# Another order of TensorE's work in a software-pipelined decoder kernel

## What was changed

TensorE's list of calls in `step` is put in a new order; no call is added or left out. X_ORDER keeps its sequence (it is only wrapped anew), and the lists of VectorE, ScalarE, GpSimd and the DMA queue keep theirs (the other edits there merge or split `if`s). `a` is true for all but the last pair, `turn` for all but the last two, `f` for all but the first.

```diff
@@ -734,110 +732,108 @@
                 if a:
                     a_product(q + 1, 1, 1, 3, xb)
                 b_turn_ctx(q, 1, xb)
+                b_turn_ctx(q, 2, xb)
                 if a:
                     a_product(q + 1, 1, 2, 0, xb)
-                b_turn_ctx(q, 2, xb)
-                if a:
+                b_turn_ctx(q, 3, xb)
+                b_turn_x1(q, 0, xb)
+                if a:
+                    a_product(q + 1, 2, 0, 0, xb)
                     a_product(q + 1, 1, 2, 1, xb)
-                b_turn_ctx(q, 3, xb)
+                b_turn_x1(q, 1, xb)
                 if a:
                     a_product(q + 1, 1, 2, 2, xb)
-                b_turn_x1(q, 0, xb)
-                if a:
+                    a_product(q + 1, 2, 0, 1, xb)
+                b_turn_x1(q, 2, xb)
+                if a:
+                    a_product(q + 1, 2, 0, 2, xb)
                     a_product(q + 1, 1, 2, 3, xb)
-                    a_product(q + 1, 2, 0, 0, xb)
-                b_turn_x1(q, 1, xb)
-                if a:
-                    a_product(q + 1, 2, 0, 1, xb)
-                    a_product(q + 1, 2, 0, 2, xb)
                     a_product(q + 1, 2, 0, 3, xb)
-                b_turn_x1(q, 2, xb)
+                b_gates_ctx(q, xb)
                 b_turn_x1(q, 3, xb)
-                b_gates_ctx(q, xb)
                 b_gates_x1(q, xb)
                 if a:
                     a_product(q + 1, 2, 1, 0, xb)
                     a_product(q + 1, 2, 1, 1, xb)
+                    a_product(q + 1, 3, 0, 0, xb)
                 b_turn_gates(q)
                 if a:
                     a_product(q + 1, 2, 1, 2, xb)
                     a_product(q + 1, 2, 1, 3, xb)
-                    a_product(q + 1, 3, 0, 0, xb)
                 b_cumulate(q)
+                b_rows(q)
                 if a:
                     a_product(q + 1, 3, 0, 1, xb)
                     a_product(q + 1, 2, 2, 0, xb)
-                b_rows(q)
-                if a:
-                    a_product(q + 1, 2, 2, 1, xb)
                 if f:
                     f_turn_x2(q - 1, 0, xb)
                 else:
                     prep_last(0)
-                if a:
-                    a_product(q + 1, 3, 0, 2, xb)
                 if f:
                     f_turn_x2(q - 1, 1, xb)
                 else:
                     prep_last(1)
-                if a:
-                    a_product(q + 1, 2, 2, 2, xb)
-                    a_product(q + 1, 2, 2, 3, xb)
                 b_max_back(q)
+                if a:
+                    a_product(q + 1, 2, 2, 1, xb)
+                    a_product(q + 1, 3, 0, 2, xb)
+                    a_product(q + 1, 3, 0, 3, xb)
                 if f:
                     f_turn_x2(q - 1, 2, xb)
                 else:
                     prep_last(2)
-                if a:
-                    a_product(q + 1, 3, 0, 3, xb)
                 if f:
                     f_turn_x2(q - 1, 3, xb)
                 else:
                     prep_last(3)
                 b_spread_max(q, 0, 0)
                 if a:
+                    a_product(q + 1, 2, 2, 2, xb)
                     a_product(q + 1, 3, 1, 0, xb)
-                b_scores(q, 0, 0, xb)
-                if a:
-                    a_product(q + 1, 3, 1, 1, xb)
                 if f:
                     f_last(q - 1, 0, 0, xb)
                 b_spread_max(q, 0, 1)
+                if a:
+                    a_product(q + 1, 3, 1, 1, xb)
+                    a_product(q + 1, 2, 2, 3, xb)
+                b_scores(q, 0, 0, xb)
+                if a:
+                    a_product(q + 1, 3, 1, 2, xb)
                 if f:
                     f_last(q - 1, 0, 1, xb)
-                if a:
-                    a_product(q + 1, 3, 1, 2, xb)
-                    a_product(q + 1, 3, 1, 3, xb)
-                if f:
                     f_last(q - 1, 0, 2, xb)
                 b_spread_max(q, 0, 2)
                 if f:
                     f_last(q - 1, 0, 3, xb)
+                    f_last(q - 1, 1, 0, xb)
                 b_scores(q, 0, 1, xb)
-                if f:
-                    f_last(q - 1, 1, 0, xb)
-                b_spread_max(q, 0, 3)
+                if a:
+                    a_product(q + 1, 3, 1, 3, xb)
                 if f:
                     f_last(q - 1, 1, 1, xb)
                     f_last(q - 1, 1, 2, xb)
+                b_spread_max(q, 0, 3)
                 if a:
                     a_product(q + 1, 3, 2, 0, xb)
+                b_scores(q, 0, 2, xb)
                 if f:
                     f_last(q - 1, 1, 3, xb)
                 if a:
                     a_product(q + 1, 3, 2, 1, xb)
-                b_scores(q, 0, 2, xb)
-                if a:
                     a_product(q + 1, 3, 2, 2, xb)
+                b_values(q, 0, 0, xb)
+                b_values(q, 0, 1, xb)
+                if a:
                     a_product(q + 1, 3, 2, 3, xb)
-                b_values(q, 0, 0, xb)
                 if turn:
                     a_turn_x(q + 2, 0, xb)
-                b_values(q, 0, 1, xb)
+                b_spread_max(q, 1, 0)
+                b_values(q, 0, 2, xb)
                 if turn:
                     a_turn_x(q + 2, 1, xb)
-                b_values(q, 0, 2, xb)
                 b_values(q, 0, 3, xb)
+                if turn:
+                    a_product(q + 2, 0, 0, 0, xb)
                 b_scores(q, 0, 3, xb)
                 b_values(q, 0, 4, xb)
                 if turn:
@@ -847,58 +843,51 @@
                 if turn:
                     a_turn_x(q + 2, 3, xb)
                 b_values(q, 0, 7, xb)
+                if turn:
+                    a_product(q + 2, 0, 0, 1, xb)
+                    a_product(q + 2, 0, 0, 2, xb)
+                    a_product(q + 2, 0, 0, 3, xb)
+                if f:
+                    f_last(q - 1, 2, 0, xb)
                 b_scores(q, 1, 0, xb)
-                b_spread_max(q, 1, 0)
-                if turn:
-                    a_product(q + 2, 0, 0, 0, xb)
-                    a_product(q + 2, 0, 0, 1, xb)
-                if f:
-                    f_last(q - 1, 2, 0, xb)
-                if turn:
-                    a_product(q + 2, 0, 0, 2, xb)
+                b_spread_max(q, 1, 1)
                 if f:
                     f_last(q - 1, 2, 1, xb)
-                b_spread_max(q, 1, 1)
-                if f:
                     f_last(q - 1, 2, 2, xb)
                     f_last(q - 1, 2, 3, xb)
                     f_last(q - 1, 3, 0, xb)
+                    f_last(q - 1, 3, 1, xb)
                 b_scores(q, 1, 1, xb)
-                if turn:
-                    a_product(q + 2, 0, 0, 3, xb)
-                if f:
-                    f_last(q - 1, 3, 1, xb)
+                b_spread_max(q, 1, 2)
+                if f:
+                    f_last(q - 1, 3, 2, xb)
                 if a:
                     a_turn_hidden(q + 1, 0, xb)
-                if f:
-                    f_last(q - 1, 3, 2, xb)
-                b_spread_max(q, 1, 2)
+                if turn:
+                    a_product(q + 2, 0, 1, 0, xb)
                 if f:
                     f_last(q - 1, 3, 3, xb)
+                if turn:
+                    a_product(q + 2, 0, 1, 1, xb)
                 b_scores(q, 1, 2, xb)
+                if turn:
+                    a_product(q + 2, 0, 2, 0, xb)
+                    a_product(q + 2, 0, 1, 2, xb)
                 b_spread_max(q, 1, 3)
-                if turn:
-                    a_product(q + 2, 0, 1, 0, xb)
-                if turn:
-                    a_product(q + 2, 0, 1, 1, xb)
                 b_values(q, 1, 0, xb)
                 if turn:
-                    a_product(q + 2, 0, 1, 2, xb)
+                    a_product(q + 2, 0, 2, 1, xb)
                 b_values(q, 1, 1, xb)
                 if a:
                     a_turn_hidden(q + 1, 1, xb)
                     a_turn_hidden(q + 1, 2, xb)
-                if turn:
+                b_values(q, 1, 2, xb)
+                b_values(q, 1, 3, xb)
+                if a:
+                    a_turn_hidden(q + 1, 3, xb)
+                if turn:
+                    a_product(q + 2, 0, 2, 2, xb)
                     a_product(q + 2, 0, 1, 3, xb)
-                    a_product(q + 2, 0, 2, 0, xb)
-                    a_product(q + 2, 0, 2, 1, xb)
-                b_values(q, 1, 2, xb)
-                if a:
-                    a_turn_hidden(q + 1, 3, xb)
-                b_values(q, 1, 3, xb)
-                if turn:
-                    a_product(q + 2, 0, 2, 2, xb)
-                if turn:
                     a_product(q + 2, 0, 2, 3, xb)
                 b_scores(q, 1, 3, xb)
                 b_values(q, 1, 4, xb)
```

More of the change, by code:

```diff
@@ L782, in step @@
                     prep_last(1)
+                b_max_back(q)
                 if a:
-                    a_product(q + 1, 2, 2, 2, xb)
-                    a_product(q + 1, 2, 2, 3, xb)
-                b_max_back(q)
```

(72 more changed lines are left out.)

## The computation

```python
f_pre, i_pre, h_pre = (x @ W.T + b for W, b in ((W_f, b_f), (W_i, b_i), (W_h, b_h)))
diff = softplus(-f_pre) - softplus(-i_pre)
log_f, log_i = -softplus(diff), -softplus(-diff)
# h[t] = exp(log_f) * h[t-1] + exp(log_i + log_g(h_pre)), along the tokens
x1 = layernorm(x + h)

ig, fg = gates(concat(x1, ctx, ctx))                  # 8 heads of 64
log_f_cum = cumsum(log_sigmoid(fg))
log_D = where(causal, log_f_cum[s] - log_f_cum[t] + ig[t], -inf)
m = max(log_D, over t); D = exp(log_D - m)
C = (x1_h @ ctx_h.T) / sqrt(64) * D
h = C / (max(abs(sum(C)), exp(-m)) + 1e-6) @ ctx_h
x2 = layernorm(x1 + headnorm(h) * norm_w)

out = layernorm(x2 + x2 @ (W + up_aux @ lora_up @ lora_down @ down_aux).T + b)
```

## The kernel as it stood

| what | value |
|---|---|
| median of 3 runs | 1558.09 us (1557.16 to 1560.33) |
| profiled execution, own time | 1551.71 us |
| its span | 1550.0 us |
| mean granted TensorE clock | 0.895 |

### Its profile

One profiled execution on the slowest core, in us unless ns is written; L12 is line 12 of the kernel. 1 busy time (PEld: TensorE's weight loads), 2 busy tenths in 40 slices (PEclk: granted clock), 3 DMA queues, 4 the chain that ended last, 5 costly groups with the idle time before them and its releaser, 6 DMA issues.

```text
span 1550.0 us, 25928 instructions
## 1 busy us (share of the span) xinstructions
PE 1323.5 (85%) x8328; PEld 819.0 (53%) x8328; DVE 1200.1 (77%) x2929; ACT 1015.5 (66%) x2137; POOL 457.2 (29%) x489
## 2 busy tenths in 40 slices
PE   5888889888898988889898888989888898988584
PEld 3345546455554645555464555546455564645452
DVE  3656888878887877878787787878778787878666
ACT  3765675857676575767757576765767676576443
POOL 2101242233324213332421333242133323314232
PEclk9998998989898888989888899988889998889687
DMA  7010201212020121203012120301212030010101
GB/s 228 15 55 1 82 1 42 69 42 68 16 92 0 41 67 41 68 5 103 0 41 68 41 68 0 108 0 41 68 41 68 0 108 0 14 69 14 41 1 54
DMA packets 65643, 72.77 MB, mean 47 GB/s; under 512 B 5840, under 2 KB 38608, under 8 KB 65604
## 3 DMA queue, kind: packets, MB, share of 16 engines
q1 hardware_dynamic: 65604, 72.28, 14.4%
HBM read 55.50 MB, written 16.78 MB: 47 GB/s over the span
## 4 chain that ended last, share of the span: by engine, by line
PE 55%; DVE 20%; issue 11%; ACT 9%; DMA 2%; SPq 1%; POOL 1%; DVEq 0%; POOLq 0%; ACTq 0%
PE bank L545 8%; PE bank L546 8%; PE bank L547 8%; DVE neg_in L1374 3%; PE bank L682 3%; PE bank L680 3%; PE bank L681 3%; PE bank L719 2%; DVE x1T_lo L1407 2%; PE bank L720 2%; PE bank L721 2%; ACT soft L976 2%; DVE xT_lo L1338 2%; PE bank L533 2%; PE bank L560 2%
## 5 line engine op out<-in xcount | busy, mean ns | idle before, releaser
L545 PE MATMUL bank<-xT_hi,w_hi 128*128 128x512 f16 x768 | 313.3, 408 | 3.9 <-DVE splus L1364 2.9
L546 PE MATMUL bank<-xT_lo,w_hi 128*128 128x512 f16 x768 | 312.1, 406 | 0.0
L547 PE MATMUL bank<-xT_hi,w_lo 128*128 128x512 f16 x768 | 311.4, 406 | 0.0
L1838 POOL TENSOR_SCALAR_AFFINE_SELECT dec<-dec 128x256 f32<-128x256 f32 x256 | 116.6, 479 | 402.4 <-ACT dec L1036 402.4
L1827 POOL TENSOR_TENSOR fgate<-splus 128x512 f32<-128x512 f32 x64 | 85.8, 1340 | 439.1 <-DVE hid L1379 254.5
L1470 DVE SCALAR_TENSOR_TENSOR wts<-bank,dec 128x384 f32<-128x384 f32 x256 | 137.0, 547 | 64.6 <-PE bank L661 58.3
L976 ACT ACTIVATE soft<-soft 128x512 f32<-128x512 f32 x192 | 119.4, 628 | 81.0 <-DVE soft L1343 76.9
L1034 ACT ACTIVATE dec<-bank,a_tok 128x256 f32<-128x256 f32 x256 | 121.2, 473 | 77.1 <-PE bank L645 77.0
L1855 POOL TENSOR_TENSOR hn<-hn,normw_bc 128x1024 f32<-128x1024 f32 x31 | 73.4, 2369 | 215.4 <-DVE hn L1523 215.4
L547 PEld LDWEIGHTS bank<-xT_hi,w_lo 128*128 128x128 f16 x768 | 79.5, 104 | 104.3 <-issue 23.8
L656 PE MATMUL bank<-x1T_hi,ctxT_hi 64*128 64x256 f16 (+1 forms) x512 | 69.7, 262 | 75.1 <-DVE xT_lo L1338 34.0
(11 more groups left out here) (173 smaller groups left out, 3201.8 us busy)
## 6 DMA issues: line engine op xcount, KB each, us to landing
x_in<-in_x_dram SPq DMA_DIRECT2D x16, 1024.0 KB, 6.2
x_res<-in_x_dram SPq DMA_DIRECT2D x16, 1024.0 KB, 6.4
ctx_v<-in_ctx_dram SPq DMA_DIRECT2D x64, 256.0 KB, 3.3
out_dram<-x2b SPq DMA_DIRECT2D x15, 1024.0 KB, 6.0
x<-in_L_attn_W_f_dram SPq DMA_DIRECT2D x1, 1024.0 KB, 5.6
x2b<-in_L_attn_W_i_dram SPq DMA_DIRECT2D x1, 1024.0 KB, 10.0
hid<-in_L_attn_W_h_dram SPq DMA_DIRECT2D x1, 1024.0 KB, 12.7
x2b<-in_L_ffn_W_dram SPq DMA_DIRECT2D x1, 1024.0 KB, 8.2
```

The lines of the kernel that those rows point to most:

```text
L545: pe.matmul(to[:, :], hi, xT_hi[:, part, :], start=(part == 0), stop=False)
L546: pe.matmul(to[:, :], hi, xT_lo[:, part, :], start=False, stop=False)
L547: mm = pe.matmul(to[:, :], lo, xT_hi[:, part, :], start=False, stop=(part == CH - 1))
```

## Timing with the edit

Change in run time: -5.5%.

| kernel | median | ratio to before (95% interval) |
|---|---|---|
| before | 1558.01 us | |
| after the change | 1472.80 us | 0.9451 (0.9434 to 0.9469) |

A forecast was written before the change was run, and what follows sets the result against it. TensorE and the VectorE queue, with ScalarE and GpSimd behind it, bind by turns; 0.2 - 1.7 - 0.5 + 0.8 + 0.3 = -0.9 us a step, 13 us in all, from 1558 to about 1545, said as 1547 us, between 1526 and 1568.

The forecast's parts named there:

- the row transposes put right behind the cumulative products: Row transposes right behind the cumulative products: 0.8 us a step of new TensorE wait.
- The waits up to the gate products: Ahead of the gate products: 4.2 us stay, cut into pieces; +0.2 us in the sum for later exp activations' products.
- The waits of the scores and of the spreads between them: Score stages: products fill xT_lo waits, 1.7 of 2.5 us a step; products moved past the row maxima's way back fill 0.5.
- The later turn of the gates: TensorE's turn of the gates comes later in the step, costing 0.3 us a step.
- The way in which it was to end slower: Later scores delay VectorE's weights, an exp blocks ScalarE's next decay; 1 us a step lost net, 1572 us; slower 0.26.
- the clock is left as it is: TensorE's granted clock, half after waits in two stretches at about 10 us a step cost, was taken as unchanged.
- a stretch vanishes: One slow-clock stretch of TensorE's step disappears: up to 5 us a step more gain, outside the sum.

## Afterwards

### Why the prediction was wrong

**The main cause.** TensorE's granted clock. In a step of the kernel before, TensorE ran at half clock (1.2 instead of 2.4 GHz) for 18.8 us, in two stretches. The first began in the last 0.7 to 1.0 us of the 4.2 us in which TensorE waits, among the gate products, for the last part of x1T_lo. The second began 1.2 to 1.4 us behind the wait of 2.1 us ahead of the fourth scores, about 40 us later. After the change the half clock came to 3.8 us a step. TensorE's matmuls, the same ones, took 81.0 us a step before and 76.0 after: 5.0 of the 6.1 us that a step became shorter. With TensorE's order left as it was before and 30 useless matmuls a step put into its three longest waits, half clock was gone from the eight steps, and the kernel took 1488.7 us, a ratio of 0.952: that is most of the 5.5%, with nothing moved and 6.9 us of work a step added. The clock here depends on what TensorE does in its waits, and the waits' ends are set mostly by VectorE.

**Which part did it.** The half of the new order that stands behind the row transposes gave 0.946 by itself, the whole of the gain. Most of that, 4.2 of the 5.4%, came with its last part, from the products behind the third scores on, which deals out the wait of 2.1 us ahead of the fourth scores: alone it gave a ratio of 0.958, with TensorE idle for 10.3 us a step against 10.2 before. That is time won without a microsecond of waiting less. The front of the new order, which cut the 4.2 us wait at the gate products to 2.2 us, gave 1.0005 alone. The middle part, which runs up to the third scores, gave 1.0015 alone with 1.0 us a step less idle time. In both, the stretch at half clock around the fourth scores grew from 10.2 us to 13.7 us in most steps. So the parts do not add up: the middle gave nothing alone, and a ratio of 0.946 instead of 0.958 together with the last part. That the one wait of 2.1 us set off the second stretch by itself is not shown: the last part also moves what follows it, and the filled kernel filled the wait of 1.5 us at the second scores as well.

**What held.** The prediction put together, from the waits alone, 0.9 us a step less; measured are 1.1 us (10.2 to 9.1). Of its terms, the row transposes put right behind the cumulative products were to wait 0.8 us, and do (6.2 us in eight steps). The waits up to the gate products were to stay in sum, cut in pieces: the one of 4.2 us is 2.2, and 0.7 us for ctx turns, 0.3 us more for x1 turns and 0.6 us for a product stand ahead of it. By the totals 0.3 us are gone, where 0.2 were forecast. The waits of the scores and of the spreads between them, 5.4 us a step, are 2.2, with 1.3 us new ahead of a product: 1.9 us less, where 1.7 and 0.5 were forecast. The later turn of the gates, forecast at 0.3 us, cost under 0.1. These make 1.4 us; pauses of under 0.15 us each, which no list of waits shows, took back 0.3. So the sum is near by errors that partly cancel. The step before took 91.3 us and not 93, which changes nothing in it. The way in which it was to end slower, VectorE waiting for scores that now come later, did not set in. What VectorE waited for scores over the eight steps, in the kernel before and in the kernel after:

```profile
DVE wts L1470 <- PE bank L661: 26.4, 32, 1.1
```
```profile
DVE wts L1465 <- PE bank L659: 18.1, 24, 2.1
```

The longest such wait did grow, from 1.1 to 2.1 us, but in sum they fell.

**The step that failed** is the sentence "the clock is left as it is". The prediction had seen both stretches at half clock in the trace, and put their cost at about 10 us a step; it measured 8.5 us (81.0 against the 72.5 us that the same matmuls take when the clock never falls). That is nine times the 0.9 us of waits that it summed up, and it was then held fixed without a reason, with "up to 5 us a step" named as what a vanished stretch would give, and given no part in the time or in the range. The time at half clock fell by 15.0 us a step, and TensorE's working time by 5.0. In the trace of the kernel before each stretch at half clock stands at or close behind TensorE's longest wait in its part of the step (4.2 us at the gates, 2.1 us at the fourth scores), and the change cuts both of these. One stretch of 10.2 us gone is about -5 us a step, -70 us in all, so the case "a stretch vanishes", at about 1558 - 13 - 70 = 1475 us, belonged in the range. That it comes within 3 us of the measured time is partly luck: both stretches shrank, and 1.6 us a step went elsewhere. A cut wait alone was not enough either, as the front of the new order shows.

The Trainium skill, page "TensorE: Matmul & The Clock Gate", says in its section "Part 1: The HAM clock gate" that back-to-back matmuls of 512 columns start 426.7 ns apart at the lower clock and 215.7 ns apart at the higher; the trace agrees, with 427 ns and 216 ns (medians) between the starts of a product's matmuls in the two. Its "Terms" put the penalty of such time at half of it, which is 9.4 us a step as an estimate for 18.8 us. Measured were 8.5: TensorE was at work for 17.7 of the 18.8 us and waited in the rest.

**What stays open.** Filled, the step's matmuls take 72.5 us at full clock. In the kernel after the change they take 76.0, of which half of 3.8 us is clock: so some 1.6 us a step went elsewhere, a part of it in turns that follow one another with short pauses that count as work here (turns of ctx and x1: 4.4 us a step against 3.9 before). This was not tried by itself. Nor did any run show why the stretch at the scores grew where other waits were cut; it began earlier, within 0.4 us of the end of the wait or about 1 us into it. After the change the clock still fell at the 2.2 us wait at the gates in seven of the eight steps (for 3.4 or 6.8 us), and behind the 1.3 us wait for xT_lo in one (for 3.4 us): the place and the neighbourhood of a wait count beside its length.

### What to carry to other kernels

Where TensorE is the busiest engine and its granted clock falls at the same places of every step, price that time first: here 18.8 us of it a step cost 8.5 us, where all the waits that went were worth 1.1. The sum of the waits does not judge a new order of TensorE's queue in such a kernel: an order that dealt out a wait of 2.1 us in pieces gave 4% with the sum unchanged, and one with 1.0 us a step less waiting gave nothing. Nor does the longest wait alone: cutting one of 4.2 us to 2.2 gave nothing while the second stretch stayed. To learn what the clock costs before reordering anything, put throw-away matmuls into a free bank inside the waits; if the kernel with more work is faster and its stretches at half clock are gone, it is the clock.

### What the runs showed of the hardware

- The clock fell although TensorE was far from idle: in the 11.5 us ahead of the second slow stretch it was busy for 9.36 us, with one wait of 2.14 us. It then stayed at half for 10.2 us, while TensorE was busy for 9.97 of 10.3 us. Where waits were cut elsewhere but not this one, the stretch grew to 13.7 us in most steps, in two kernels.
- The same VectorE minimum over 128x512 fp32 takes 0.42 us at the median and up to 2.56 us where GpSimd is in its additions. In the kernel before, GpSimd's add ran from 737.19 to 739.59 us, and VectorE's minimum that began at 737.31 ended at 739.87; after the change one began at 620.31 beside an add from 619.45 to 621.87 and took 1.84 us. The Trainium skill, page "SBUF — State Buffer", section "SBUF: two separate sides", calls the port pair of the two an exclusive lock for the whole instruction; both ends, some 0.3 us behind the add's, agree with it. In the kernel before, VectorE made the last two parts of x1T_lo right behind this minimum, and the gate products that waited for them started at 741.28 us; no run took the overlap away.
